# A third evacuation buffer for the two-batch tiles, and the double landing of M in slot 5 in place of slot 7

**Trace summary.** How to read it: one execution, slowest core, us unless ns; L and a number is a source line. 1 busy time by engine, 2 the same in 40 slices (tenths; PEclk the granted TensorE clock), 3 DMA queues, 4 the chain that set the end, 5 groups by cost and what they waited for, 6 DMA issues and landing times.

```text
span 2054.0 us, 31332 instructions
## 1 busy us (share of the span) xinstructions
PE 2028.0 (99%) x9168; PEld 1682.9 (82%) x9168; DVE 1521.8 (74%) x2416; ACT 1320.9 (64%) x3005; POOL 1342.0 (65%) x1463
## 2 busy tenths in 40 slices
PE   8998999999999999999999999999999999999998
PEld 6887878888888888888888888888888888888887
DVE  7567777776777777777777767777777777787776
ACT  4455666766766666666666667666666666666654
POOL 2136767766676766767676676767677676767564
PEclk9999999999999999999999999999999999999999
DMA  7657978878887887978788787878767576766653
GB/s 257 199 179 219 257 224 241 256 222 247 228 222 209 216 228 206 228 199 230 202 223 228 205 230 198 231 200 217 215 185 208 174 207 178 202 184 192 176 171 117
DMA packets 502489, 431.53 MB, mean 210 GB/s; under 512 B 54832, under 2 KB 408240, under 8 KB 502320
## 3 DMA queue, kind: packets, MB, share of 16 engines
q1 hardware_dynamic: 502320, 429.54, 74.8%
HBM read 251.33 MB, written 178.06 MB: 209 GB/s over the span
## 4 chain that ended last, share of the span: by engine, by line
PE 88%; DMA 3%; DVE 2%; ACT 2%; SPq 2%; issue 2%; POOL 2%; DVEq 0%; ACTq 0%; POOLq 0%
PE bank L161 36%; PE bank L1117 21%; PE bank L166 18%; PE bank L1120 10%; DMA m_scratch<-evac 2%; PE bank L821 1%; PE bank L820 1%; POOL area L1403 1%; POOL area L1396 1%; DVE N_lo L928 0%; DMA stage_more<-ffn_wT_dram 0%; SPq L306 0%; DVE area L1257 0%; PE bank L818 0%; DVE row_max L1262 0%
## 5 line engine op out<-in xcount | busy, mean ns | idle before, releaser
L1396 POOL TENSOR_TENSOR area<-area,row_max 128x256 f32<-128x256 f32 x512 | 353.7, 711 | 148.8 <-DVE row_max L1262 148.8
L1117 PE MATMUL bank<-N_hi,pT_hi 128*128 128x512 f32 x1024 | 398.8, 389 | 2.7 <-DVE N_lo L928 1.3
L161 PE MATMUL bank<-M_hi,xT_hi 128*128 128x512 f32 x1024 | 399.5, 390 | 0.0
L161 PE MATMUL bank<-M_lo,xT_hi 128*128 128x512 f32 x1024 | 399.4, 390 | 0.0
L1117 PE MATMUL bank<-N_lo,pT_hi 128*128 128x512 f32 x1024 | 398.6, 389 | 0.0
L1163 ACT CAST pT_hi<-turned 128x512 fp32r<-128x512 f32 x256 | 159.1, 621 | 332.9 <-DVE turned L1279 332.7
L1403 POOL TENSOR_TENSOR area<-area,row_inv 128x512 f32<-128x512 f32 x256 | 268.8, 1050 | 117.7 <-DVE row_inv L1271 117.6
L1420 POOL TENSOR_TENSOR area<-area 128x512 f32<-128x512 f32 x127 | 165.2, 1301 | 241.2 <-ACT area L1202 241.2
L1268 DVE TENSOR_REDUCE row_sum<-area 128x8 f32<-128x512 f32 x256 | 174.3, 681 | 167.3 <-ACT area L1158 166.4
L1288 DVE TENSOR_TENSOR pT_lo<-turned,pT_hi 128x512 fp32r<-128x512 f32 x256 | 195.4, 763 | 118.5 <-ACT pT_hi L1163 118.5
L166 PE MATMUL bank<-M_hi,xT_lo 128*128 128x512 f32 x1024 | 273.8, 389 | 0.1
(11 more groups left out here) (176 smaller groups left out, 3920.7 us busy)
## 6 DMA issues: line engine op xcount, KB each, us to landing
p_scratch<-area SPq DMA_DIRECT2D x256, 256.0 KB, 2.6
p_moved<-p_scratch SPq DMA_DIRECT2D x512, 128.0 KB, 4.3
area<-x_dram SPq DMA_DIRECT2D x128, 256.0 KB, 4.5
area<-x_turned_dram SPq DMA_DIRECT2D x128, 256.0 KB, 4.0
x_scratch<-area SPq DMA_DIRECT2D x127, 256.0 KB, 3.0
x_moved<-x_scratch SPq DMA_DIRECT2D x508, 64.0 KB, 3.6
y_dram<-area SPq DMA_DIRECT2D x127, 256.0 KB, 3.7
land<-m_scratch SPq DMA_DIRECT2D x120, 256.0 KB, 2.8
```

The lines of the kernel that those rows point to most:

```text
L161: mm = eng.matmul(ps, sh, mv, start=(n == 0), stop=False)
L1117: pe.matmul(O_ps[:], st(pT_hi, k), n_cols(mv, k), start=(k == 0 and mv is N_hi), stop=False)
L1396: last = pool.tensor_tensor(s, s, row.to_broadcast([P, 2, 4, J2]), ALU.subtract)
```

**Timings so far.**

| | us |
|---|---|
| median of 3 runs | 2056.62 |
| lowest and highest | 2056.35, 2058.41 |
| the profiled execution's own time | 2056.16 |
| its span | 2054.0 |
| TensorE matmuls, busy | 2028.0 (99%) |
| VectorE, busy | 1521.8 (74%) |
| ScalarE, busy | 1320.9 (64%) |
| GpSimd, busy | 1342.0 (65%) |

**Reference program.**

```
def reference(x, ctx, fside, ln1_w, ln1_b, ln2_w, ln2_b, Wq, Wkv, Wout, ffn_w, aux1, aux2, ffn_bias):
    # x: (16, 1024, 512), ctx: (16, 64, 512), fside: (16, 16); 16 heads of 64
    xn   = layernorm(ctx) * ln1_w + ln1_b               # keys and values come from the context
    ln   = layernorm(layernorm(x)) * ln2_w + ln2_b      # queries come from x
    q    = (ln @ Wq), per head * (1 + fside) + fside
    k, v = split(xn @ Wkv)
    attn = softmax(q @ k^T * 64 ** -0.5)                # per batch and head, 1024 x 64
    x    = x + (attn @ v) @ Wout
    h    = layernorm(x) @ ffn_w @ aux1 @ aux2
    return x + tanh(h + ffn_bias)
```

**Modification.** Two-batch tiles 0 to 23 take turns in three evacuation buffers, the third being columns 256 to 511 of k_raw, which two-batch groups do not use; tiles 24 to 31 alternate between the first two as before. The first load of K for a four-batch group (kp 8), which fills all of k_raw, waits for the stores from the third buffer. The stores have one semaphore for each buffer, and the counts follow. Landing 5 is split at the end of slot 5 and landing 6 is loaded at the end of the same slot; from slot 6 on landing t is split in slot t and landing t + 1 loaded in its middle. Before, that shift was made around slots 7 and 8: landing 7 was split at the end of slot 7, and landing 8 loaded and split in slot 8.

```diff
--- before.py
+++ after.py
@@ -590,7 +590,7 @@
         s_m1r = two("s_m1r")
         s_m1w = sem("s_m1w")
         s_k0in, s_k0h, s_k0l, s_wstw = (sem(n) for n in ("s_k0in", "s_k0h", "s_k0l", "s_wstw"))
-        s_wst, s_tw_half = [sem(f"s_wst{i}") for i in range(4)], two("s_tw_half")
+        s_wst, s_tw_half = [sem(f"s_wst{i}") for i in range(4)], [sem(f"s_tw_half{i}") for i in range(3)]
         s_mt, s_tsum, s_tev, s_tw = sem("s_mt"), sem("s_tsum"), sem("s_tev"), sem("s_tw")
         s_land, s_lh, s_ll = sem("s_land"), sem("s_lh"), sem("s_ll")
         s_n, s_nh, s_nl = sem("s_n"), sem("s_nh"), sem("s_nl")
@@ -781,6 +781,8 @@
             if kp < TILES // 4:
                 b0, nb = GROUPS[kp // 8]
                 at_least(sp, s_kl, kp)
+                if kp == 8:
+                    sp.wait_ge(s_tw_half[2], 16 * halves_before(32, 2))
                 for half in range(2):
                     sp.dma_start(k_raw[half * DH:(half + 1) * DH, 0:2 * nb * CTX].rearrange("e (h c) -> e h c", h=2),
                                  kv_scratch[0, kp % 8, :, b0:b0 + nb, :].rearrange("(h e) b j -> e h (b j)", h=2)).then_inc(s_kin, 16)
@@ -796,10 +798,17 @@
             eng.wait_ge(s_kh, kp + 1)
             eng.tensor_tensor(k_lo[:, cols], k_raw[:, cols], k_hi[:, cols].bitcast(F32), ALU.subtract).then_inc(s_kl, 1)
 
+        half_bufs = [evac[:, 0:2 * P], evac[:, 2 * P:4 * P], k_raw[:, 2 * P:4 * P]]
+
+        def half_at(n):
+            return n % 3 if n < 24 else n % 2
+
+        def halves_before(n, i):
+            return sum(half_at(u) == i for u in range(n))
+
         def tile_bufs(n):
             nb = GROUPS[n // 32][1]
-            at = (n % 2) * 2 * P if nb == 2 else 0
-            return nb, tile_ps[:], evac[:, at:at + nb * P]
+            return nb, tile_ps[:], half_bufs[half_at(n)] if nb == 2 else evac[:]
 
         def tile_pe(pe, n):
             nb, ps, _ = tile_bufs(n)
@@ -840,10 +849,10 @@
             if n == 0:
                 act.wait_ge(s_kvo, 4 * PAIRS)
             if nb == 2:
-                at_least(act, s_tw_half[n % 2], 16 * (n // 2))
+                at_least(act, s_tw_half[half_at(n)], 16 * halves_before(n, half_at(n)))
             elif n == 32:
-                for q in s_tw_half:
-                    act.wait_ge(q, 16 * 16)
+                for i in range(2):
+                    act.wait_ge(s_tw_half[i], 16 * halves_before(32, i))
             else:
                 act.wait_ge(s_tw, 16 * (n - 32))
             act.copy(buf.rearrange("p (b h j) -> p h b j", b=nb, h=2),
@@ -857,11 +866,11 @@
             else:
                 sp.wait_ge(s_tev, n + 1)
             sp.dma_start(m_scratch[b0:b0 + nb, dc, p // 4, :, (p % 4) * P:(p % 4 + 1) * P].rearrange("b d c -> d b c"),
-                         buf.rearrange("p (b c) -> p b c", b=nb)).then_inc(s_tw_half[n % 2] if nb == 2 else s_tw, 16)
+                         buf.rearrange("p (b c) -> p b c", b=nb)).then_inc(s_tw_half[half_at(n)] if nb == 2 else s_tw, 16)
 
         def landed_in(t):
 
-            if t < TPB:
+            if t < 6:
                 return t - 1 if t else None
             return t if t < T - TPB else None
 
@@ -876,8 +885,8 @@
             if j % 4 == 0:
                 stored = 16 * (j // 4 + 1)
                 if b + 1 == 2:
-                    for q in s_tw_half:
-                        sp.wait_ge(q, 16 * stored // 2)
+                    for i in range(3):
+                        sp.wait_ge(s_tw_half[i], 16 * halves_before(stored, i))
                 if b + 1 in (4, 8, 12):
                     sp.wait_ge(s_tw, 16 * (32 * ((b + 1) // 4 - 1) + stored))
             sp.dma_start(land[:], m_scratch[b + 1, j % 4, j // 4]).then_inc(s_land, 16)
@@ -1023,8 +1032,6 @@
                 for a in range(4):
                     src = p_scratch[u % 2].rearrange("(g r) (a w) -> a r g w", g=4, a=4)[a]
                     sp.dma_start(p_moved[a * J2:(a + 1) * J2, :].rearrange("p (g w) -> p g w", g=4), src).then_inc(s_pr, 16)
-            if t == TPB:
-                load_land(sp, t)
             store("D", t - 1)
             if t == T - TPB:
                 sp.wait_ge(s_tw, 16 * (TILES - 32))
@@ -1052,9 +1059,9 @@
                 load_k(sp, kp + 1)
             if m == 0 and 0 < t < T:
                 load_v(sp, t // TPB)
-            elif 1 < t < TPB:
+            elif 1 < t < 6:
                 load_land(sp, t)
-            elif TPB <= t < T - TPB - 1:
+            elif 5 < t < T - TPB - 1:
                 load_land(sp, t + 1)
             if m == TPB - 1 and t + 1 < T:
                 load_bias(sp, (t + 1) // TPB)
@@ -1072,6 +1079,8 @@
             store("C")
             if t < 2:
                 load_land(sp, t)
+            elif t == 5:
+                load_land(sp, 6)
             elif m == 0 and t + 1 < T - TPB:
                 load_land(sp, t + 1)
 
@@ -1204,7 +1213,7 @@
             if tile_of(t - 4) and t - 4 < LAST - 1:
                 ln2_stats(t - 4)
                 x2T_hi_part(t - 4)
-            if t > 1 and t != TPB and landed_in(t) is not None:
+            if t > 1 and landed_in(t) is not None:
                 land_hi(act, landed_in(t))
             if t == 0:
                 v_prepare_act(act, 0)
@@ -1219,8 +1228,6 @@
             if t < 2:
                 fold_n_act(act, 0, (range(3), range(3, 5))[t])
             elif t > 2:
-                if t == TPB:
-                    land_hi(act, TPB)
                 if t + 1 < T:
                     ln1_stats(act, t + 1, (t + 1) % RING)
             evacuate("B")
@@ -1243,7 +1250,7 @@
                 v_prepare_act(act, t // TPB)
             if m == 1 and 1 < t < T:
                 fold_n_act(act, t - 1, range(8))
-            if t == TPB - 1:
+            if t == 5:
                 land_hi(act, t)
 
         def slot_dve(dve, t, m):
@@ -1424,7 +1431,7 @@
                 subtract_maximum(0)
             if t == 1:
                 xT_split_lo(pool, 2)
-            if landed_in(t) is not None and t > 2 and t != TPB:
+            if t > 2 and landed_in(t) is not None:
                 land_lo(pool, landed_in(t))
             if t == 1:
                 k_split_lo(pool, 0)
@@ -1437,8 +1444,6 @@
             if t == 2:
                 land_lo(pool, 1)
                 xT_split_lo(pool, 3)
-            if t == TPB:
-                land_lo(pool, TPB)
             if t < T:
                 normalise(0)
                 normalise(1)
```

**Outcome.** Run time stayed within half a per cent, down by 0.20%.

The changed kernel takes 2052.94 us (median of 18 runs, 2050.95 to 2055.29), the kernel before 2056.76 us in the same series (18 runs, 2055.74 to 2058.68): 3.8 us less, a ratio of 0.9980 with a 95% interval of 0.9974 to 0.9986. The profiled execution took 2051.61 us, its span 2049.4 us against 2054.0 us.

A forecast was written before the change was run, and what follows sets the result against it. TensorE was taken to bound the kernel, 2028.0 us busy of a 2054.0 us span. Slot 8's 3.7 us and slot 3's 2.5 us summed to 6.2 us, giving 2050.4 us, range 2047.8 to 2054.0.

The forecast's parts named there:

- two stalls: TensorE idle 2.00 us in 190 to 200 us (slot 3) and 2.18 us in 262 to 277 us (slot 8), clock below 1.
- The third buffer in slot 3: Tile 5's evacuation no longer waits 1.54 us for tile 3's store: about 1.5 us idle, perhaps 1.29 us slow matmuls.
- The removed landing wait in slot 8: Loading in the middle of slot 7 removes ScalarE's 2.52 us wait: 2.18 us idle plus 1.49 us slow matmuls, 3.7 us.
- The price in slot 6: Landing 6, issued about 4 us before ScalarE wants it, may make it wait about 1 us; TensorE should not feel it.
- The rival: Slot 6's landing takes 5 us or more, moving the stall there; slot 3 stalls on another store: about 2057 us; no chance given.

**Why the prediction was right in direction and range, and too large in its sum.**

Forecast were 2050.4 us in a range of 2047.8 to 2054.0, a gain of 6.2 us; measured were 2052.94 us and a gain of 3.8 us. (A slot is the stretch from one row tile's first scores matmul to the next one's; a landing is the load and the split of an eighth of M, the matrix of the scores; landing 8 is the first for batch 2.) The main cause of the measured gain is two waits of TensorE: behind the store that held an evacuation buffer in slot 3, and behind landing 8 in slot 8. Slots 3 and 4 became 2.54 us shorter and slot 8 4.24 us. What kept the gain from 6.2 us is slot 9, which grew by 2.49 us: there TensorE now waits for VectorE.

**That TensorE bounds the kernel, and that two stalls are all there is to win near the change: right.** From slot 26 to near the end TensorE has no idle time in either trace, and the stretch takes 1457.4 us in both.

**The third buffer in slot 3, forecast 1.5 to 2.8 us and taken as 2.5: right in its sum, in part by luck.** Slots 3 and 4 went from 30.60 to 28.06 us, 2.54 us less: the idle time fell from 2.00 to 1.08 us, 0.92 us where about 1.5 were forecast, and the busy time by 1.62 us where 1.29 were forecast, as the matmuls behind the stall kept full clock (granted clock 0.94 to 1.00). What is left is one wait of 1.01 us for VectorE's sum. With the third buffer alone they took 28.06 and 28.08 us in two traces, with the landings alone 30.28 us. Timed alone, the third buffer gave 2.0 us (interval 0.2 to 3.7).

**The removed landing wait in slot 8, forecast 3.7 us that stay (2.18 us of idle time, 1.49 us of slow matmuls): this is the step that failed.** The slot itself gained more than forecast, 18.88 to 14.64 us: 2.18 us of idle time and 2.06 us of slow matmuls. But the prediction let the whole stay because TensorE hardly waited behind slot 8 in the kernel before. It did not wait there because its slow matmuls had let ScalarE and VectorE catch up. Both have extra work at the end of slot 8, the split of V of batch 1 (1.24 us on ScalarE, on VectorE 1.42 us before and 1.83 us after the change). With its matmuls at full clock TensorE reaches slot 9 first and waits 2.01 us for VectorE's sums. So the term is 4.24 - 2.49 = 1.75 us in place of 3.7, and it was the part of the slow matmuls that did not stay. Timed alone, the moved landings gave 1.6 us; the interval, -0.2 to 3.3 us, just includes no gain at all.

That VectorE's V work is the cause was shown by leaving out 1.38 us of it, upon which slot 9 shrank by 1.29 us; by giving tiles 24 to 27 the third buffer too, which took off 0.49 us; and by both together, which took slot 9 to 20.66 us, near the 20.08 us of before, and the kernel to 6.7 us below before, though with a part of V not worked out.

That the slow matmuls had hidden this, and not the idle time of the stall, was shown by two executions of the kernel with the third buffer and the old landings. One had slow matmuls in slot 8 and slot 9 at 20.10 us. The other had a stall of 2.85 us but full clock, and slot 9 at 22.02 us, as long as the 22.08 us of the changed kernel with three buffers up to tile 27, which has neither the stall nor the wait of tile 26. In the stall VectorE stood still as well (idle 4.01 us in the kernel before), so taking its idle time away cost nothing in slot 9.

**A part of this was in the diff and was passed over:** tiles 24 to 31 keep two buffers. The wait of tile 26 for the store of tile 24 is 2.30 us in the changed kernel, and makes VectorE's sum of that tile about 1 us late. Of this 0.5 us reaches the V work and slot 9; the rest is covered by the load of V, for which ScalarE waits 0.47 us once tile 26 no longer waits.

**The price in slot 6, forecast about 1 us on ScalarE and nothing on TensorE: right.** The wait was 0.95 us, and slots 5 to 7 took 44.18 us against 44.31. The rival, that the stall would only move there, did not come about. With two buffers, though, those slots took 45.29 us, so the third buffer may be what keeps this price small; one trace shows it.

**The chance of faster by over 0.2% was set at 0.76.** The measured ratio is 0.9980, that of the two medians 0.9981, with an interval from 0.9974 to 0.9986: the runs do not say on which side of that bound the gain lies. The range held because it reached down to a gain of 2.6 us, less than half of what was forecast.

**What to carry to other kernels.**

The cost of a stall of the bounding engine has two parts, and they are not won back alike. Its idle time was won in full here, because the engine that TensorE waited for had stood still in the stall as well (VectorE idle for 4.01 us). Slow matmuls behind the stall are another matter: VectorE took 4.88 us from the stall to its V work when they were slow and 4.89 us when they were not. Their cost is real where the others have slack, and hides their lateness where they have none. So before it is put into the sum, look at the slots behind for work that the other engines do only there, and ask where they would stand if the matmuls had been at full clock: a bounding engine with no idle time behind a stall does not show that there is slack. And when a rotation of buffers is changed for a part of the tiles, follow the first tiles behind that part.

**What the runs showed of the hardware.**

The clock did not follow the length of the stall. It fell to its lower level of two, 1.2 GHz (0.50 in the profile's rows), behind 2.2 us of idle time in slot 8 of the kernel before and behind 3.9 us with the third buffer alone, but stayed at 2.4 GHz in another execution of that same kernel with 2.8 us idle at the same place. This is the second trace's clock, from the stall on:

```profile
266.00:270.00 4.00, 1.35 (x6) 0.77 (x5) 0.37 (x1) 3.21 (x9) 2.27 (x2) 1.00 0.68 210
270.00:272.00 2.00, 1.80 (x9) 1.57 (x10) 1.86 (x6) 1.01 (x3) 0.79 (x1) 1.00 1.02 245
272.00:274.00 2.00, 2.00 (x12) 1.68 (x11) 1.19 (x3) 1.27 (x3) 2.00 (x3) 1.00 0.66 202
```

and this the first trace's:

```profile
272.00:274.00 2.00, 2.00 (x7) 1.61 (x6) 1.87 (x5) 0.38 (x2) 1.51 (x2) 0.50 1.01 275
```

The Trainium skill, page "TensorE: Matmul & The Clock Gate", section "What's actually happening", names these two levels as the only ones that the gate was measured at, and says that its activity window is free-running, so that the same kernel changes level at different points. The two traces of one kernel fit that: the same place, once with the low level and once without.

The stretch ahead of slot 3 is a large source of spread between executions: over the eight traces slot 3 began between 181.07 and 184.84 us, a difference as large as the effect of the change. Slots in which no transfer is late and the clock does not fall repeat far better, 28.06 to 28.12 us for slots 3 and 4 in six traces, while slot 8 with the old landings took 17.74 and 21.56 us in two traces of one kernel. So effects of this size are read from the slots that repeat and only confirmed by the medians.
